# Moving the issue of the row-maximum DMA from ScalarE to SyncE in a four-layer transformer kernel

## The chip, the cores and the metric

The kernel runs on one core of one Trainium2 chip. The metric is the device time of one execution in microseconds; the kernel before took 1457.93 us (median of three runs, 1449.5 to 1459.25). The engines are named as the profile does: PE (TensorE), DVE (VectorE), ACT (ScalarE), POOL (GpSimd) and SP (SyncE, whose only work here is to issue DMAs).

## The reference

`x` is [8, 512, 128] in fp32. Four layers follow each other, each added to its input and normalised:

```python
x = _layernorm(x + _L0_attn_ref(x, Wqkv, Wproj))       # 16 heads of 8, RoPE, causal softmax, projection
x = _layernorm(x + _L0_ffn_ref(x, ...))                # mixture of 7 routed experts (top 2) and a shared one
x = _layernorm(x + _L1_attn_ref(x, Wq, Wk, Wv))        # 16 heads of 8, RoPE, full softmax, no projection
x = _layernorm(x + _L1_ffn_ref(x, ...))                # dense, 128 -> 512 -> 512 -> 512 -> 128
```

Inside an attention, per head: `scores = Q @ K.T / sqrt(8)`, softmax over keys, times V. Only the two attentions are touched by the change; both come from one function with `causal` on or off.

## The kernel before

**Tiling.** `attention` handles 8 batches of 512 tokens. The 16 heads of a batch are cut into 4 head groups of 4 heads, so an attention has G = 32 groups; group n belongs to batch b = n // 4 and is its number t = n % 4. A group has U units, 12 with the causal mask and 16 without; a unit is one score matmul tile of one head.

**Staging.** Q and K of a batch are projected, rotated and split into a high and a low part (`hi`, `lo`). SP then copies these into the buffers `kst[r]` and `qst[r]` (two of each, r = b % 2), where each head has 24 rows (8 high, 8 high, 8 low, in different order for Q and K) and Q has a 25th row, `KROWS`, for the negative row maximum. This copy is `stack(b)` (L295 to L311): 12 DMAs for K and 12 for Q. From batch 2 on it waits until the scores of batch b-2 are done (L299), since they read the same buffers, and for `hi` and `lo`.

**The loop over groups** (L558 to L569 on PE). In unit u of group n, PE computes `scores(n, u)`, then `maxima(n + 2, u)`, whose result gives the row maxima of a group two ahead, then some value matmuls of a finished tile, and `warm`, matmuls that only keep PE occupied. DVE reduces the maxima matmuls to row maxima `mx`. In one step of the group (step 3 with the mask, step 1 without) PE transposes `mx` of group n+1 ("maxT"); ACT copies the result into `mrow[n % 2]`, negated, one unit later (L406), and the row then goes by DMA into row `KROWS` of `qst` (L416). `scores(n, 0)` waits for that DMA (`s_mst`, L504). `maxima(n, 0)` of the first group of a batch waits for the whole stack of that batch (`s_kst`, `s_qst`, L517, L518). Each engine works through its own instructions in order, so what stands behind a waiting instruction waits too.

**ACT's work** (L437 to L449): the exponentials of the scores (three PSUM buffers, so scores can be three units ahead), `out_read` and the small read-outs, and the DMA of `mrow`, before which it waits for its own copy to end (L415).

**SP's work** (L313 to L321): the loads of x (causal attention only), `stack(0)`, then `ahead`, which in the second attention loads the weights of the dense layer behind it (10 DMAs, L1509), then `stack(1)` to `stack(7)`.

Of the kernel before, what the change touches and what calls it, by code (L numbers as in the profile page):

```python
# [4 lines left out]
F32 = mybir.dt.float32  # L5
# [6 lines left out]
P = 128  # L12
C = 128
B, T = 8, 512
QT = T // P
# [3 lines left out]
NG = H // HG  # L19
PARTS = 3  # L20
QUAD = 32
KROWS = 3 * D
# [212 lines left out]
def attention(nc, sems, x, x_dram, ident, maskw, weights, wproj, cos, sin, tag, ahead=None):  # L235
# [5 lines left out]
    G = B * NG  # L241
# [5 lines left out]
    with ExitStack() as ctx:  # L247
# [3 lines left out]
        def sbuf(name, shape, dt=F32):  # L251
            return ctx.enter_context(nc.sbuf_tensor(tag + name, shape, dt))


        qst = [sbuf(f"qst{r}", [P, NG, T], F32R) for r in range(2)]
# [10 lines left out]
        mrow = [sbuf(f"mrow{i}", [HG * QT, P], F32R) for i in range(2)]  # L266
# [17 lines left out]
        s_made, s_read, s_swap, s_turn, s_hi, s_lo = sems.made, sems.read, sems.swap, sems.turn, sems.hi, sems.lo  # L284
        s_kst, s_qst, s_mst, s_den, s_res, s_ln = sems.kst, sems.qst, sems.mst, sems.den, sems.res, sems.ln
# [6 lines left out]
        with nc.Block() as block:  # L292
            @block.sync
            def _(sp):
                def stack(b):  # L295

                    r = b % 2
                    if b >= 2:
                        sp.wait_ge(s_score, (b - 1) * NG * U)  # L299
                    for name, dst, s_dst, hi_rows, lo_rows in (("k", kst[r], s_kst[r], (D, 2 * D), (0,)),  # L300
                                                               ("q", qst[r], s_qst[r], (0, D), (2 * D,))):
                        sp.wait_ge(s_hi[name], b + 1)
                        for i in range(HG):
                            for row in hi_rows:
                                sp.dma_start(dst[QUAD * i + row:QUAD * i + row + D, :, :].bitcast(F32),
                                             hi[name][QUAD * i:QUAD * i + QUAD, :].bitcast(F32)).then_inc(s_dst, 16)
                        sp.wait_ge(s_lo[name], b + 1)
                        for i in range(HG):
                            for row in lo_rows:
                                sp.dma_start(dst[QUAD * i + row:QUAD * i + row + D, :, :].bitcast(F32),  # L310
                                             lo[name][QUAD * i:QUAD * i + QUAD, :].bitcast(F32)).then_inc(s_dst, 16)  # L311

                if causal:  # L313
                    for b in range(B):
                        sp.dma_start(x[:, QT * b:QT * b + QT, :], x_dram[b]).then_inc(s_load[b], 16)
                sp.wait_ge(s_ones, 2)
                stack(0)
                if ahead is not None:
                    ahead(sp)
                for b in range(1, B):  # L320
                    stack(b)  # L321

            def rope(eng, b, name, step):

# [20 lines left out]
            def _(pool):  # L345
# [9 lines left out]
                def hide(n, j):  # L355

                    k, (col, _) = sh.tile_of[j], sh.piece_of[j]
                    pool.wait_ge(s_exp, n * U + (k + 1) * HG)
                    diag = prob[k][:, :, col:col + P]
                    pool.affine_select(out=diag, in_=diag, compare_op=ALU.is_ge, fill=0.0, base=0,  # L360
                                       pattern=[[0, HG], [1, P]], channel_multiplier=-1).then_inc(s_mask, 1)
# [19 lines left out]
            @block.scalar  # L381
            def _(act):
                def read_out(name, n):

                    act.wait_ge(s_made[name], n + 1)
                    ps_x = ps_j[place[name, n][0]]
                    if name == "xT":
                        if n:
                            act.wait_ge(s_made["v"], n)
                        ins = act.activation(xT[:, :], ps_x[:, :], ACT.Copy)  # L390
                    elif name in "kq":
                        if n:
                            act.wait_ge(s_swap[name], n)
                            act.wait_ge(s_turn[name], 3 * n)
                        ins = act.activation(raw[name][:, :], ps_x[:, :], ACT.Copy)
                    elif name == "v":
                        if n < 2:
                            act.wait_ge(s_vinit, 4)
                        else:
                            act.wait_ge(s_pv, (n - 1) * NG * QT)  # L400
                        ins = act.activation(vst[n % 2][:, :, :, 0:D],
                                             ps_x[:, :].rearrange("p (j h d) -> p j h d", j=QT, h=H), ACT.Copy)
                    elif name == "maxT":
                        if n >= 2:
                            act.wait_ge(s_mst, (n - 1) * 16)
                        ins = act.activation(mrow[n % 2][:, :], ps_x[0:HG * QT, 0:P], ACT.Copy, scale=-1.0)  # L406
                    else:
                        assert name == "yT"
                        if n:
                            act.wait_ge(s_made["proj"], n)  # L410
                        ins = act.activation(yT[:, :], ps_x[:, :], ACT.Copy)
                    ins.then_inc(s_read[name], 1)
                    if name == "maxT":
                        b, t = divmod(n, NG)
                        act.wait_ge(s_read["maxT"], n + 1)  # L415
                        act.dma_start(qst[b % 2][KROWS:P:QUAD, t, :].bitcast(F32).rearrange("i (j q) -> i j q", j=QT),  # L416
                                      mrow[n % 2][:, :].bitcast(F32)).then_inc(s_mst, 16)

                def exponentials(n, u):

                    k, i = divmod(u, HG)
                    g = n * U + u
                    w = sum(w for _, _, w in sh.score[k])
                    act.wait_ge(s_score, g + 1)
                    if i == 0 and n:
                        act.wait_ge(s_pv, sh.tile_free(n - 1, k))
                    act.activation(prob[k][:, i, 0:w], ps_s[g % SB][:, 0:w], ACT.Exp, scale=float(D) ** -0.5)\  # L427
                        .then_inc(s_exp, 1)

                def out_read(n):  # L430

                    act.wait_ge(s_pv, (n + 1) * QT)
                    if n:
                        act.wait_ge(s_made["norm"], n)
                    act.activation(oT[:, :], ps_o[:, :], ACT.Copy).then_inc(s_oT, 1)  # L435

                for name, n in START:  # L437
                    read_out(name, n)
                for n in range(G):
                    for u in range(U):  # L440
                        exponentials(n, u)
                        if u == sh.out_at and n:
                            out_read(n - 1)
                        for name, m in sh.behind(n, u, 1):
                            if name not in ("norm", "proj"):
                                read_out(name, m)
                out_read(G - 1)
                if causal:
                    read_out("yT", B - 1)  # L449
# [1583 lines left out]
```

## Time and profile before

| | us |
|---|---|
| median of three runs | 1457.93 |
| the profiled execution, own time | 1459.25 |
| its span in the profile | 1457.5 |
| causal attention, group loop | about 73 to 443 |
| full attention, group loop | about 733 to 1150 |
| PE busy | 1224.3 |
| DVE busy | 923.8 |
| ACT busy | 791.2 |

A busy sum says how much an engine has to do, not what sets the end: several of these engines wait for each other within every group. The chain of work that ended last covers only the dense layer here, so for the attentions the timelines of the engines are the views to read.

### The profile page before, as it was taken

What the parts mean: (1) busy time and instruction counts of PE and PEld (TensorE: products, weight loads), DVE (VectorE), ACT (ScalarE), POOL (GpSimd) and SP (SyncE); (2) the same over time, 40 slices, a digit from 0 to 9 for tenths busy, and PEclk for the clock granted to TensorE, in tenths of its full rate; (3) what the DMA queues carried; (4) which work ended last, traced back from release to release, by engine and by line L of the source; (5) the groups of instructions that cost most, each with busy time, mean ns of one, the idle gap of its engine ahead of it and who ended that gap; (6) DMA issues with size and microseconds to landing.
All of it is one profiled execution on the core that took longest, in us unless ns stands there. A gap on an engine that the chain in (4) does not pass through costs nothing. (4 is left out here: it accounts for less than half of the span.)

```text
span 1457.5 us, 28689 instructions
## 1 busy us (share of the span) xinstructions
PE 1224.3 (84%) x10443; PEld 711.0 (49%) x10443; DVE 923.8 (63%) x2838; ACT 791.2 (54%) x1543; POOL 520.8 (36%) x476
## 2 busy tenths in 40 slices
PE   3399888888994976883499999999999959999996
PEld 1245444444443645761144344334343348888885
DVE  3367876678756592537488898888898251345443
ACT  1056655566564833433067677767677635555553
POOL 3225543555322674753303113113110014445452
PEclk9999999999896988995589999999999879999998
DMA  4502212321103103441712122132120000000000
GB/s 103 68 3 46 39 23 31 45 40 27 28 3 112 37 0 95 109 74 20 131 25 31 17 45 32 15 45 31 16 46 2 2 15 8 15 14 15 27 9 15
DMA packets 55948, 53.26 MB, mean 37 GB/s; under 512 B 8000, under 2 KB 38720, under 8 KB 55824
## 3 DMA queue, kind: packets, MB, share of 16 engines
q1 hardware_dynamic: 50528, 47.81, 17.1%
q0 software_dynamic: 3696, 2.76, 1.4%
q8 instruction: 77, 1.26, 0.4%
q10 hardware_dynamic: 1600, 1.05, 0.3%
q14 instruction: 47, 0.39, 0.1%
HBM read 15.74 MB, written 8.06 MB: 16 GB/s over the span
## 5 line engine op out<-in xcount | busy, mean ns | idle before, releaser
L427 ACT ACTIVATE a_prob<-a_ps_s 128x512 f32<-128x512 f32 (+1 forms) x896 | 466.5, 572 | 295.7 <-PE a_ps_s L508 272.5
L594 DVE TENSOR_REDUCE a_mx<-a_ps_m 128x1 f32<-128x512 f32 x512 | 329.2, 685 | 81.9 <-PE a_ps_m L523 80.0
L523 PE MATMUL a_ps_m<-a_kst,a_qst 24*128 24x512 f32 (+3 forms) x1024 | 278.4, 472 | 53.9 <-DMA a_qst<-a_lo_q 38.5
L591 DVE CUSTOM_DVE_ANT_0 a_junk<-a_ps_m,maskw 128x384 f32<-128x384 f32 (+3 forms) x512 | 227.3, 486 | 112.4 <-PE a_ps_m L523 112.0
L545 PE MATMUL a_ps_o<-a_prob,a_vst 128*32 128x256 f32 (+2 forms) x3840 | 279.5, 377 | 14.5 <-ACT a_oT L435 9.9
L508 PE MATMUL a_ps_s<-a_qst,a_kst 25*128 25x512 f32 (+3 forms) x1024 | 247.3, 457 | 22.7 <-ACT a_prob L427 13.7
L508 PEld LDWEIGHTS a_ps_s<-a_qst,a_kst 25*128 25x128 f32 x1024 | 108.9, 190 | 178.5 <-ACT a_prob L427 104.6
L459 PE MATMUL a_ps_s<-a_kst 128*32 128x256 f32 x2000 | 164.6, 403 | 3.6 <-ACT a_prob L427 3.5
L523 PEld LDWEIGHTS a_ps_m<-a_kst,a_qst 24*128 24x128 f32 x1024 | 124.4, 196 | 82.8 <-issue 53.3
L360 POOL TENSOR_SCALAR_AFFINE_SELECT a_prob<-a_prob 128x512 f32<-128x512 f32 x128 | 79.8, 635 | 228.7 <-ACT a_prob L427 228.7
L545 PEld LDWEIGHTS a_ps_o<-a_prob,a_vst 128*32 128x32 f32 x3840 | 85.1, 111 | 114.4 <-issue 62.6
L327 POOL TENSOR_TENSOR a_rot_k<-a_rot_k,sin_table 128x512 f32<-128x512 f32 x16 | 20.4, 1277 | 277.5 <-DVE a_rot_k L602 277.5
L1692 POOL TENSOR_TENSOR f_hid_lo<-f_gelu_h,f_hid_hi 128x512 fp32r<-128x512 f32 x64 | 83.1, 1298 | 101.4 <-ACT f_hid_hi L1655 101.4
L1730 PE MATMUL f_ps_h<-f_hid_hi,f_h_hi 128*128 128x512 f32 x256 | 103.2, 403 | 4.1 <-POOL f_hid_lo L1692 4.1
L1732 PE MATMUL f_ps_h<-f_hid_lo,f_h_hi 128*128 128x512 f32 x256 | 101.5, 396 | 0.0
L1731 PE MATMUL f_ps_h<-f_hid_hi,f_h_lo 128*128 128x512 f32 x256 | 100.7, 394 | 0.0
L1692 POOL TENSOR_TENSOR f_hid_lo<-f_gated_h,f_hid_hi 128x512 fp32r<-128x512 f32 x32 | 41.5, 1296 | 155.9 <-ACT f_hid_hi L1644 155.1
L459 PEld LDWEIGHTS a_ps_s<-a_kst 128*32 128x32 f32 x2000 | 64.5, 116 | 43.8 <-ACT a_prob L427 15.5
L1827 DVE SCALAR_TENSOR_TENSOR f_u<-f_th,f_ps_a 128x512 f32<-128x512 f32 x32 | 21.9, 683 | 56.4 <-ACT f_th L1639 56.4
L1730 PEld LDWEIGHTS f_ps_h<-f_hid_hi,f_h_hi 128*128 128x128 f32 x256 | 48.6, 190 | 16.1 <-POOL f_hid_lo L1692 6.6
L1732 PEld LDWEIGHTS f_ps_h<-f_hid_lo,f_h_hi 128*128 128x128 f32 x256 | 48.6, 190 | 11.1
L1731 PEld LDWEIGHTS f_ps_h<-f_hid_hi,f_h_lo 128*128 128x128 f32 x256 | 48.7, 190 | 10.1
(292 smaller groups left out, 1929.8 us busy)
## 6 DMA issues: line engine op xcount, KB each, us to landing
a_kst<-a_hi_k SPq DMA_DIRECT2D x128, 64.0 KB
a_qst<-a_hi_q SPq DMA_DIRECT2D x128, 64.0 KB
f_w<-in_L_ffn_W_dram SPq DMA_DIRECT2D x21, 256.0 KB
a_kst<-a_lo_k SPq DMA_DIRECT2D x64, 64.0 KB
a_qst<-a_lo_q SPq DMA_DIRECT2D x64, 64.0 KB
x_tiles<-in_L_attn_x_dram SPq DMA_DIRECT2D x8, 256.0 KB, 4.9
normed_rows_dram<-f_nrm SPq DMA_DIRECT2D x8, 256.0 KB, 2.3
f_hT_hi<-expert_sums_dram SPq DMA_DIRECT2D x4, 512.0 KB, 6.1
```

Source lines behind the costliest of these rows:

```text
L360: pool.affine_select(out=diag, in_=diag, compare_op=ALU.is_ge, fill=0.0, base=0, pattern=[[0, HG], [1, P]], channel_multiplier=-1).then_in ...
L427: act.activation(prob[k][:, i, 0:w], ps_s[g % SB][:, 0:w], ACT.Exp, scale=float(D) ** -0.5)\
L459: pe.matmul(ps_s[g % SB][VW * i:VW * i + VW, 0:2 * P], kst[r][:, t, VW * i:VW * i + VW].bitcast(F32), kst[r][:, t, 0:2 * P].bitcast(F32), ...
L508: last = pe.matmul(ps_s[g % SB][:, col:col + w], kst[r][lo_row:end, t, P * j:P * j + P], qst[r][lo_row:end, t, T - w:T], start=True, stop= ...
L523: last = pe.matmul(ps_m[g % MB][:, col:col + w], qst[r][lo_row:end, t, P * j:P * j + P], kst[r][lo_row:end, t, 0:w], start=True, stop=True)
L545: last = pe.matmul(ps_o[VW * i:VW * i + VW, end - w:end], vst[b % 2][:, j, HG * t + i, :], prob[k][:, i, col + at:col + at + w], start=(j ...
L591: ins = dve.tensor_tensor_reduce(junk[g % MB][:, col:col + w], bank[:, col:col + w], maskw[:, T - w:T], 1.0, -3.0e38, ALU.add, ALU.max, out)
L594: ins = dve.reduce_max(out, bank[:, col:col + w], AX.X)
L1692: pool.tensor_tensor(dst, src[:, :], hi.bitcast(F32), ALU.subtract).then_inc(s_lo, 1)
L1730: pe.matmul(out, w_hi[w][:, k, cols], hi, start=start, stop=False)
L1731: pe.matmul(out, w_lo[w][:, k, cols], hi, start=False, stop=False)
L1732: return pe.matmul(out, w_hi[w][:, k, cols], lo, start=False, stop=stop)
```

## The change

The DMA that takes the row maximum into `qst` is issued by SP in place of ACT. It gets a function of its own, `max_row`, which waits for ACT's copy. SP's order becomes: `stack(0)`, `max_row(0)`, `ahead`, and then, for each group n, `max_row(n + 1)`, followed by `stack(n // 4 + 1)` if n is the first group of its batch. ACT loses the wait for its own copy and the issue. Nothing else changes: the same DMAs move the same bytes to the same places.

```diff
+                def max_row(n):
+
+                    b, t = divmod(n, NG)
+                    sp.wait_ge(s_read["maxT"], n + 1)
+                    sp.dma_start(qst[b % 2][KROWS:P:QUAD, t, :].bitcast(F32).rearrange("i (j q) -> i j q", j=QT),
+                                 mrow[n % 2][:, :].bitcast(F32)).then_inc(s_mst, 16)
+
                 if causal:
                     for b in range(B):
                         sp.dma_start(x[:, QT * b:QT * b + QT, :], x_dram[b]).then_inc(s_load[b], 16)
                 sp.wait_ge(s_ones, 2)
                 stack(0)
+                max_row(0)
                 if ahead is not None:
                     ahead(sp)
-                for b in range(1, B):
-                    stack(b)
+                for n in range(G):
+                    if n + 1 < G:
+                        max_row(n + 1)
+                    if n % NG == 0 and n // NG + 1 < B:
+                        stack(n // NG + 1)
...
                     ins.then_inc(s_read[name], 1)
-                    if name == "maxT":
-                        b, t = divmod(n, NG)
-                        act.wait_ge(s_read["maxT"], n + 1)
-                        act.dma_start(qst[b % 2][KROWS:P:QUAD, t, :].bitcast(F32).rearrange("i (j q) -> i j q", j=QT),
-                                      mrow[n % 2][:, :].bitcast(F32)).then_inc(s_mst, 16)
```

## Rows read from the trace of the kernel before

**Rows 1.** The page, part 1: busy time, share of the span, instructions of each engine.
```profile
PE 1224.3 (84%) x10443; PEld 711.0 (49%) x10443; DVE 923.8 (63%) x2838; ACT 791.2 (54%) x1543; POOL 520.8 (36%) x476
```

**Rows 2.** Tile `a_mrow`: its DMA issue (ns min/median/max), who waited (us, times).
```profile
L416 ACTq DMA_DIRECT2D a_qst<-a_mrow x64: 542/543/607, 62.3 to 1144.5; - x64
...
  ACT a_prob L427: 21.1, 34
```

**Rows 3.** Timelines of ACT, then PE: start us, us, engine, line [idle before <-releaser].
```profile
166.57 0.25 ACT L406 ACTIVATE a_mrow<-a_ps_x 16x128 fp32r<-16x128 f32 x1
...
167.44 1.08 ACT L427 ACTIVATE a_prob<-a_ps_s 128x512 f32<-128x512 f32 x2 [0.62 <-ACT a_mrow L406]
...
176.52 0.25 ACT L406 ACTIVATE a_mrow<-a_ps_x 16x128 fp32r<-16x128 f32 x1
...
168.09 0.38 PE L508 MATMUL a_ps_s<-a_qst,a_kst 25*128 25x256 f32 x1 [0.58 <-ACT a_prob L427]
```

**Rows 4.** Timeline of SP, causal attention: stack DMAs (start us, us, times).
```profile
117.21 5.67 SPq L305 DMA_DIRECT2D a_kst<-a_hi_k  x8
...
162.27 6.63 SPq L305 DMA_DIRECT2D a_kst<-a_hi_k  x8
...
177.79 2.81 SPq L310 DMA_DIRECT2D a_qst<-a_lo_q  x4
...
310.60 5.73 SPq L305 DMA_DIRECT2D a_kst<-a_hi_k  x8
```

**Rows 5.** Windows of 1 us: busy per engine, PEclk, DMA share, GB/s at the end.
```profile
186.00:187.00 1.00, 0.30 (x1) 0.00 (x0) 0.00 (x0) 0.66 (x2) 0.00 (x0) 1.00 0.01 0
...
331.00:332.00 1.00, 0.64 (x12) 0.13 (x4) 0.96 (x7) 0.00 (x0) 0.13 (x1) 1.00 0.04 6
```

**Rows 6.** Timeline of PE, causal attention: first maxima matmul (L523) of a stack.
```profile
140.64 0.46 PE L523 MATMUL a_ps_m<-a_kst,a_qst 24*128 24x512 f32 x1 [0.48 <-issue]
...
187.78 0.47 PE L523 MATMUL a_ps_m<-a_kst,a_qst 24*128 24x512 f32 x1 [1.48 <-issue]
...
333.13 0.50 PE L523 MATMUL a_ps_m<-a_kst,a_qst 24*128 24x512 f32 x1
```

**Rows 7.** Full attention: timelines of SP, ACT (two) and PE, one window.
```profile
785.42 5.68 SPq L305 DMA_DIRECT2D a_kst<-a_hi_k  x8
...
789.33 0.25 ACT L406 ACTIVATE a_mrow<-a_ps_x 16x128 fp32r<-16x128 f32 x1
...
790.20 1.57 ACT L427 ACTIVATE a_prob<-a_ps_s 128x512 f32<-128x512 f32 x3 [0.62 <-PE a_ps_s L508]
...
811.75 0.50 PE L508 MATMUL a_ps_s<-a_qst,a_kst 25*128 25x512 f32 x1
...
810.00:811.00 1.00, 1.00 (x18) 0.33 (x10) 0.97 (x4) 0.74 (x2) 0.00 (x0) 1.00 0.05 8
```

**Rows 8.** Starts of both attentions: timelines of SP, ACT and PE.
```profile
43.73 5.63 SPq L305 DMA_DIRECT2D a_kst<-a_hi_k  x8
...
73.62 0.79 PE L508 MATMUL a_ps_s<-a_qst,a_kst 25*128 25x512 f32 x1 [7.07 <-DMA a_qst<-a_mrow]
...
96.91 0.49 PE L508 MATMUL a_ps_s<-a_qst,a_kst 25*128 25x512 f32 x1
...
702.58 0.44 SPq L1511 DMA_DIRECT2D f1w_w<-in_L_ffn_w_w_dram  x1
...
715.86 5.69 SPq L305 DMA_DIRECT2D a_kst<-a_hi_k  x8
...
725.28 0.27 ACT L406 ACTIVATE a_mrow<-a_ps_x 16x128 fp32r<-16x128 f32 x1 [31.80 <-PE a_ps_x L482]
...
758.65 0.50 PE L508 MATMUL a_ps_s<-a_qst,a_kst 25*128 25x512 f32 x1
```

**Rows 9.** Windows from group 4b+2's start to the next S: columns as rows 5.
```profile
139.80:162.30 22.50, 19.82 (x258) 10.12 (x258) 17.56 (x81) 14.45 (x32) 8.13 (x11) 1.00 0.01 3
...
284.60:310.60 26.00, 23.66 (x257) 12.05 (x257) 17.60 (x81) 13.47 (x30) 8.10 (x10) 0.81 0.01 2
```

## Prediction, made before the change was run

> **What bounds the kernel now.** I read the page first [rows 1]: PE is busy 84% of the span, ACT 54%, DVE 63%. None of these says what one queue's order costs, so I went on to the two attention stages, the only places that the diff touches. The line view of the moved DMA [rows 2] shows 64 issues of 0.54 us on ACT, one per head group, and who waits for the small copy ahead of it: the next exponential, 34 times, 21.1 us in all. The ACT timeline of one group [rows 3] shows the shape: copy at 166.57, its end at 166.82, next exponential at 167.44, that is 0.62 us after the copy's end; PE's next score matmul then waits 0.58 us for ACT.
>
> The SP timeline of attention 0 [rows 4] is the view that decides. Before the change SP does one thing: it stacks K and Q of the next batch, 24 DMAs of 64 KB, 12 for K and 12 for Q. For batch 3 they run from 162.27 to 180.60, which is 18.3 us of issue (about 0.7 us each). Call S the start of a batch's first stack DMA; it is when the scores of the group before have let go of the buffers, so S is also the start of group 4b. The same pattern stands six times in attention 0 and six times in attention 1. Stack b+1 is due at the first maxima matmul of group 4b+2, because the maxima run two groups ahead. The one-microsecond windows [rows 5] show the DMA share down to 0.01 at 186 for the stack with S = 162.27, 5.4 us after the last issue; PE's first maxima matmul comes at 187.78 [rows 6], after idling, while DVE and ACT are dry as well. So in attention 0, the causal one, the stack is already late. Of the six, four have this gap on PE, with the first maxima matmul between S+23.4 (140.64, for S = 117.21) and S+25.5 (187.78), mean S+24.5; only two, the first of them S = 310.60 with 333.13, had landed in time, at S+22.5. An undisturbed group takes 9.95 us from copy to copy (166.57 to 176.52), so two groups leave no room for a later start.
>
> In attention 1 a group lasts longer. S = 785.42, the DMA share is down to 0.05 at 810, and group 4b+2's first score matmul runs at 811.75, S+26.3, with no gap [rows 7]; the pattern stands six times. With the 1.8 us from drained (186) to used (187.78) of attention 0, and its S+22.5 to S+25.5, the stack has a slack of 1 to 4 us here.
>
> **The change, part by part.**
>
> *Removed from ACT:* one wait for its own copy and one DMA issue per group: 0.62 us x 64 = 39.7 us of ACT's time [rows 2, 3]. It shortens the kernel only where ACT sets the pace. In the groups 4b and 4b+1 the next thing on the path is the stack, so nothing is gained there. What counts are groups 4b+2 and 4b+3 of seven batches and all four of the last: 18 in each attention. In attention 0 PE waits 0.58 us for ACT behind the copy, so the bounds are 0 and 0.62, and I take 0.5 as nearly all of it shows as a PE wait: -9 us. In attention 1 the exponential behind the issue came after a score matmul, not after the copy [rows 7]; bounds 0 and 0.62 again, and by that row 0.15: -3 us. Together -12 us.
>
> *Moved: where stack b+1 may start.* In the new SP order, max_row(4b+1) stands ahead of stack(b+1). SP therefore cannot begin the stack at S; it first waits until ACT has copied maxT of group 4b+1. That copy starts at 166.57 = S+4.3 (attention 0) and 789.33 = S+3.9 (attention 1) [rows 3, 7], ends 0.25 later, then SP issues its small DMA (not seen on SP before; between 0.54, its issue on ACT, and 0.7, that of a stack DMA: I take 0.7, with 0.1 for the wake-up). The stack starts at S+5.35 in attention 0, S+4.95 in attention 1. The landing is set by the transfer, not by the issue, in the four batches where PE idled, so it shifts rigidly.
>
> *Added behind the stack:* max_row(4b+2). Its copy is ready at 176.52 = S+14.3, but SP is in the middle of the stack and gets to it at S+22.8 at the earliest (S+5.35+17.4). PE's scores of group 4b+2 wait for it, and in PE's order the maxima, values and warming matmuls of that group and all that comes later stand behind them; ACT, DVE and POOL wait for those. It lands right behind the stack. So the score matmul (0.5 us) that used to run before the gap comes after it.
>
> *Attention 0, six stacks:* for the four late ones 5.35+0.5 = 5.85 each, 23.4; for the two in time 5.35 less a slack of up to 1.5, 4.5 each. Sum +32 us. The lower bound is a landing that follows the last issue, as at S = 310.60 (18.3 us of issue end at about 329, the DMA share is 0.04 by 331 [rows 5], so 2.5 us later): S+5.35+17.4+2.5+1.8 = S+27.05 in all six, against a mean of 23.9 before, +19.
>
> *Attention 1, six stacks:* from first stack DMA to first use I take the 24.5 of attention 0 (22.5 to 25.5; the row of 785.42 gives about 25.5). New first score: S+4.95+24.5 = S+29.5 against S+26.3: +3 each, +18 us. Lower bound 0 (S+26.7 by the issue alone), upper 6 x 5 = 30.
>
> *The starts.* In attention 0, SP used to issue stack(1) at 43.73 right after stack(0), and the small DMA of group 0, issued at 62.3 on ACT's queue [rows 2], was not seen by PE until 73.62, when that traffic had drained [rows 8]: a wait of 7.1 us. Now stack(1) comes only after max_row(1), so group 0 starts 7.1 us earlier (66.5); but stack(1) is first issued 5.35 after that, at 71.9 instead of 43.73, and is usable at 71.9+24.5 = 96.4, where group 2 used to start at 96.91 and would have been at 89.8. Net 0. In attention 1 the weight loads (702.58 to 715.86, 13.3 us of SP) move behind max_row(0), whose copy was at 725.28, and stack(1), 715.86 before, behind those and behind max_row(1) [rows 8]. The loads run from 726.3 to 739.6, stack(1) starts at 740.3 and is usable at 764.8, against a start of group 2 at 758.65: +6 us, less something because stack(0) no longer shares the DMA engines with the loads. I take +5, between 0 and 10.
>
> *The clock.* PE idles longer in each batch. The windows view [rows 9] gives its price: the two groups behind the gap took 22.5 and 21.6 us where PE hadn't stood long and the granted clock was 1.00 (2.4 GHz), but 23.1, 24.6 and 26.0 at mean clocks of 0.93, 0.86 and 0.81 (part of it at the half level, 1.2 GHz); the first and the last of these five are in the rows. A gap thus costs 2.5 us more on average. Newly gapped in attention 0: the start and the three stacks that had little or no gap, 10 us; in attention 1 the gaps are short: 2 us more. Bounds 0 and 35 (all 14 places as the 26.0 row). I take +12.
>
> *A page's rule against this.* The trace shows PE waiting behind SP's order. The Trainium skill, DMA: Bandwidth & Descriptors, section "Issuing engines are not separate DMA queues", says that DMAs of all issuing engines run on the same 16 DMA engines and that the choice of issuer saves only the sequencer's time, usually small. By that alone the sum would be the -12 us of ACT. Rows 4 agree that the time at stake is the sequencer's, but SP's 18.3 us per stack are not small, and an order with waits in it is more than issue time.
>
> **Sum:** +32 +18 +0 +5 +12 -12 = +55 us. The profiled execution took 1459.25 us (span 1457.5), the median is 1457.93. 1459.25+55 = 1514; against the median 1513. I predict 1514, slower by 3.8%.
>
> **Rivals.**
> 1. *Attention 1 absorbs it.* Landing follows the last issue. Then +19 (attention 0), 0 (attention 1), +3 starts, +6 clock, -12: +16 us, 1475. For: the batch at 310.60. Against: the stacks of 162.27 and 785.42 drained 5 to 7 us behind their last issue [rows 5, 7], so the transfer sets the landing. 12%.
> 2. *The clock costs most.* All 14 gaps like the 26.0 row: 4 us instead of 2.5 or less, +35 in place of +12: 1537, up to 1550 with the upper bound of attention 1. 10%.
> 3. *Faster: ACT's relief reaches the path in every group.* This needs PE and DVE to work on ahead while the stack is late, which in-order PE can't do. Price -39.7 us: 1420. It decides if first maxima of group 4b+2 come no later than S+24 in attention 0; the issue alone, 5.35+17.4 = 22.8 plus a drain of 2.5, is against it. 3%.
> 4. *Nothing measurable.* Late stacks as in rival 1 with 0.62 saved in every one of the 36 groups that count (-22) : +6, 1465. 3%.
>
> **From these to the numbers.** The forecast (both attentions stall for the late stack) has 72%, its own range 1488 to 1540. The whole range, 1478 to 1545, takes in most of rival 2 and some of rival 1. A difference under 1% (14.6 us) is about what a measurement of this kernel cannot tell from none. Faster: rival 3, 0.03. Within 1%: rival 4 and part of rival 1, 0.08. Slower: 0.89.
>
> **What would show it.** Each step has a row of its own in the new profile: SP's first stack DMA of a batch some 5 us behind the scores that free the buffer, straight behind a small one; PE waiting for the DMA that fills a_qst from a_mrow or a_lo_q once per batch, 12 to 14 times, of 6 to 8 us in attention 0 and 3 to 5 in attention 1; no exponential waiting for a_mrow; more half-clock stretches right behind each gap; copy to copy under 9.95 us in undisturbed groups. Wrong if the stack lands in time despite its start, or if the groups between gaps shrink by more than 0.6 us.

## Result: 3.1% slower, and where the time went

The changed kernel took 1500.82 us (median of four, 1495.87 to 1503.41) against 1455.03 us before (now the median of four runs), a ratio of 1.031 with a 95% interval of 1.026 to 1.036. The forecast was 1514, range 1478 to 1545: the way and the size are right, and it was some 13 us too high. The profiled execution took 1501.69 us with a span of 1500.0, 42.5 more than the span before.

The page after, part 1 (answers to rows 1):
```profile
PE 1239.8 (83%) x10443; PEld 726.8 (48%) x10443; DVE 921.8 (61%) x2838; ACT 788.9 (53%) x1543; POOL 521.6 (35%) x476
```
PE's busy sum grew by 15.5 us with the same number of instructions, while its mean granted clock fell from 0.917 to 0.891; DVE, ACT and POOL hardly moved. The rest of what grew is waiting. The line view of tile `a_mrow`, after (answers to rows 2; the issue is now SP's, and who waited follows: us, times):
```profile
L317 SPq DMA_DIRECT2D a_qst<-a_mrow x64: 520/531/573, 61.9 to 1187.7; - x64
...
  PEld a_ps_s L514: 72.4, 14
  PE a_ps_s L514: 67.4, 14
```
No exponential waits for `a_mrow` any more, but PE's first score matmul of a group does, 14 times, 67.4 us in all: once for each of the seven stacks of both attentions, 4.3 to 7.2 us each in the causal one (41.1 in all) and 0.2 to 5.8 in the full one (26.3). One of them, as rows 4 and 6 showed it before. SP's timeline after (start us, us; the x4 on L317 merges four issues with the waits between them):
```profile
139.01 33.69 SPq L317 DMA_DIRECT2D a_qst<-a_mrow  x4
172.82 5.69 SPq L305 DMA_DIRECT2D a_kst<-a_hi_k  x8
...
187.06 2.79 SPq L310 DMA_DIRECT2D a_qst<-a_lo_q  x4
189.90 37.47 SPq L317 DMA_DIRECT2D a_qst<-a_mrow  x4
```
ACT's timeline and PE's around it:
```profile
171.91 0.25 ACT L417 ACTIVATE a_mrow<-a_ps_x 16x128 fp32r<-16x128 f32 x1
172.07 0.57 ACT L433 ACTIVATE a_prob<-a_ps_s 128x512 f32<-128x512 f32 x1
...
181.46 0.25 ACT L417 ACTIVATE a_mrow<-a_ps_x 16x128 fp32r<-16x128 f32 x1
```
```profile
198.41 0.79 PE L514 MATMUL a_ps_s<-a_qst,a_kst 25*128 25x512 f32 x1 [7.18 <-DMA a_qst<-a_mrow]
```
The stack starts 0.66 us after the copy of row 9 has ended (172.16 to 172.82, the row's own issue lies between), not when the scores let go of the buffers. Row 10 is copied at 181.46 but SP reaches it at 189.90. PE has nothing for 7.18 us. The exponential now follows the copy at once (172.07; it was 0.62 us behind the copy's end in rows 3), and copy to copy is 9.55 us, not 9.95.

Windows before (first two) and after (us, busy of PE, PEld, DVE, ACT, POOL, granted clock, DMA share, GB/s): the restart of a group, from its first scores to its copy, and the same 384 us of the causal loop.
```profile
333.10:337.30 4.20, 4.20 (x78) 2.48 (x81) 3.41 (x13) 3.17 (x7) 0.63 (x1) 1.00 0.02 4
66.00:450.00 384.00, 333.84 (x4137) 179.61 (x4136) 267.66 (x1248) 216.00 (x480) 154.81 (x188) 0.94 0.18 28
```
```profile
190.00:198.40 8.40, 1.23 (x6) 0.93 (x5) 0.00 (x0) 0.00 (x0) 0.00 (x0) 0.50 0.44 52
198.40:205.10 6.70, 6.69 (x77) 3.35 (x81) 3.76 (x15) 3.24 (x7) 0.64 (x1) 0.60 0.01 2
66.00:450.00 384.00, 321.26 (x3791) 173.21 (x3793) 253.43 (x1175) 197.06 (x441) 147.54 (x176) 0.86 0.20 31
```
From 190 to 198.4 almost nothing but the DMA engines is at work. The granted clock is at its half level there (0.50, 1.2 GHz) and still 0.60 on average over the restart, and the work that takes 4.2 us at full clock takes 6.7. It was 6.6 to 7.0 behind all seven gaps of the causal attention. Not all of this is new: in three batches of the kernel before, behind PE's gaps of 1.4 to 1.8 us, the copy came 5.7 to 6.9 us after the first maxima.

**The sum, measured.** The copies of the row (L406, L417) are one mark per group, 32 in each attention, so the intervals between them split the difference:

| part | recorded | measured |
|---|---|---|
| six stacks, causal, clock with it | +32 +10 | 132.9 - 88.3 = +44.6 |
| six stacks, full, clock with it | +18 +2 | 106.3 - 84.3 = +22.0 |
| the two starts | 0 +5 | -2.3 and -2.5 |
| all other groups (ACT's relief, recorded alone) | -12 | -2.7 and -15.7 |
| sum | +55 | +43.3 (spans: +42.5) |

The stack parts are the sums of the six intervals that hold a stack's landing (copy 4b+2 to copy 4b+3). The start of the full attention includes 1.6 us by which the stretch from the last copy of the causal attention to the first of the full one was shorter. The other groups hold the relief together with what the clock does behind a restart, so they are not the relief by itself; e2 below is closer to that.

### The profile page after: what moved, and what is told of

It reads as the page before. It is cut to its first block and busy times, and to the rows that moved or that the text cites. A ratio compares the mean times of both kernels' runs of the same rounds, so it can differ in the third digit from the quotient of the medians.

```text
span 1500.0 us, 28689 instructions
## 1 busy us (share of the span) xinstructions
PE 1239.8 (83%) x10443; PEld 726.8 (48%) x10443; DVE 921.8 (61%) x2838; ACT 788.9 (53%) x1543; POOL 521.6 (35%) x476
## 5 line engine op out<-in xcount | busy, mean ns | idle before, releaser
L529 PE MATMUL a_ps_m<-a_kst,a_qst 24*128 24x512 f32 (+3 forms) x1024 | 284.1, 480 | 43.8 <-DMA a_qst<-a_lo_q 36.8
L514 PE MATMUL a_ps_s<-a_qst,a_kst 25*128 25x512 f32 (+3 forms) x1024 | 246.4, 464 | 76.9 <-DMA a_qst<-a_mrow 67.4
L551 PE MATMUL a_ps_o<-a_prob,a_vst 128*32 128x256 f32 (+2 forms) x3840 | 286.6, 387 | 2.9 <-ACT a_oT L441 2.1
L465 PE MATMUL a_ps_s<-a_kst 128*32 128x256 f32 x2000 | 169.8, 414 | 0.0
L529 PEld LDWEIGHTS a_ps_m<-a_kst,a_qst 24*128 24x128 f32 x1024 | 129.1, 200 | 72.1 <-issue 40.4
L465 PEld LDWEIGHTS a_ps_s<-a_kst 128*32 128x32 f32 x2000 | 68.7, 119 | 35.4 <-issue 7.3
```

What stands on the lines that cost most here:

```text
L465: pe.matmul(ps_s[g % SB][VW * i:VW * i + VW, 0:2 * P], kst[r][:, t, VW * i:VW * i + VW].bitcast(F32), kst[r][:, t, 0:2 * P].bitcast(F32), ...
L514: last = pe.matmul(ps_s[g % SB][:, col:col + w], kst[r][lo_row:end, t, P * j:P * j + P], qst[r][lo_row:end, t, T - w:T], start=True, stop= ...
L529: last = pe.matmul(ps_m[g % MB][:, col:col + w], qst[r][lo_row:end, t, P * j:P * j + P], kst[r][lo_row:end, t, 0:w], start=True, stop=True)
L551: last = pe.matmul(ps_o[VW * i:VW * i + VW, end - w:end], vst[b % 2][:, j, HG * t + i, :], prob[k][:, i, col + at:col + at + w], start=(j ...
```

## Experiments

Theory A: the loss is SP's order, in which the stack starts late. Theory B: it is that the rows share SP's hardware queue with the stacks. Ratios are to the kernel before, run beside each on the same chip. The experiments and the changed kernel ran on several chips, so between them the ratios are the safer comparison.

**e1, only the lateness.** To the kernel before:
```diff
                 stack(0)
+                sp.wait_ge(s_read["maxT"], 1)
                 if ahead is not None:
                     ahead(sp)
                 for b in range(1, B):
+                    sp.wait_ge(s_read["maxT"], (b - 1) * NG + 2)
                     stack(b)
```


> The kernel before, with the maximum rows still issued by ACT; SP only waits, ahead of each stack, for the same copies that it waits for in the changed kernel. It has the late stacks and not the relief of ACT nor the row queued behind the stack. Theory A (the late start of the stack is the loss): about 4.4 us later in each of 12 stacks less the slack, +33 to +40 us in the causal attention and +5 to +15 in the full one, 1495 to 1510. Theory B (the loss comes from the rows sharing SP's hardware queue with the stacks, and not from when the stack starts): within 10 us of the kernel before.

1502.48 us, ratio 1.037 (1.028 to 1.046), +53 us: the whole loss, with no row on SP. From first to last copy, +32 us in the causal attention and +16 in the full one. Theory B falls. PE's timeline of e1 at the same batch:
```profile
191.61 0.50 PE L510 MATMUL a_ps_s<-a_qst,a_kst 25*128 25x512 f32 x1
197.88 0.76 PE L525 MATMUL a_ps_m<-a_kst,a_qst 24*128 24x512 f32 x1 [5.77 <-issue]
```
Here the scores run ahead of the gap, since ACT's row is there, and the maxima (L525) wait for the stack. The gap is there all the same.

**e2, only the relief.** ACT's wait and DMA are taken out and nothing issues them; the scores wait for `s_read["maxT"]`. So the kernel leaves the row maximum out of the softmax; that row of the Q buffers is set to 0 once.
```diff
                     ins.then_inc(s_read[name], 1)
-                    if name == "maxT":
...
-                        act.dma_start(qst[b % 2][KROWS:P:QUAD, t, :].bitcast(F32).rearrange("i (j q) -> i j q", j=QT),
-                                      mrow[n % 2][:, :].bitcast(F32)).then_inc(s_mst, 16)
```


> The kernel before without the DMA of the maximum rows: neither ACT nor SP issues it, row KROWS of the Q buffers is 0 throughout and the scores wait for ACT's copy instead (this leaves the row maximum out of the softmax). SP's order is that of before, so this is ACT's relief by itself, plus a first group that waits for no DMA. Recorded view (relief on the path 0.5 us a group in 18 groups of the causal attention, 0.15 in the full one): -12 us, and -7 us for the first wait. The trace after points to 0.56 us in every one of 31 groups of the full attention: -17 there, -5 to -9 in the causal one, -7 for the start: 1425 to 1432.

1421.63 us, ratio 0.981 (0.975 to 0.987), -28 us. It was expected at 1425 to 1432, so the gain is a little larger. In the full attention -20.8 us between first and last copy, in the causal one -14.1. Of the 14.1, 7.3 are the first interval (15.78 before, 8.44 here), in which group 0 of the kernel before waits for its DMA to land; that isn't ACT's relief. So the relief was worth some 21 of the 28 us, where the prediction gave it 12, and most of it lies in the full attention. The landing of the row and its packets are gone too in e2; e8 below, which has them, comes out the same.

**e3 and e5, one attention at a time.** `if not causal: return` (e3) or `if causal: return` (e5) at the head of `max_row`, and ACT's issue kept for that attention.

> The changed kernel in the causal attention, the kernel before in the full one (rows issued by ACT there). By the recorded sum the causal attention has +33 of +55 us; by the trace after it has +38 of +43. Theory A with a larger relief in the full attention expects 1492 to 1498, that is within 6 us of the changed kernel. If the two attentions shared the loss as the recorded sum has it, 1487.

> The kernel before in the causal attention, the changed one in the full attention only. The trace after has the full attention 5 us longer than before from first to last copy, the recorded sum 22 us (18 stacks, 5 start, 2 clock, -3 relief). Theory A with the larger relief (0.57 us in each group that isn't waiting for a stack): +3 to +8 us on the kernel before. The recorded sum: +22.

e3 took 1492.46 us, ratio 1.029 (1.022 to 1.036), +42 us; e5 1461.2 us, ratio 1.0075 (1.004 to 1.011), +11. The causal attention carries four fifths of the loss or more: the two add up to 53 us where the changed kernel lost 46, within the intervals. The full one is under the recorded +22 and above the +3 to +8 expected of e5: by its trace, one of the shorter runs, +5 between first and last copy, with seven waits of PE for the row, 29.4 us in all, and the relief against them.

**e6, the stack one row later.**
```diff
-                    if n % NG == 0 and n // NG + 1 < B:
+                    if n % NG == 1 and n // NG + 1 < B:
                         stack(n // NG + 1)
```


> The changed kernel with the stack of the next batch one row later in SP's order: after row 4b+2 in place of row 4b+1, so it starts about one group period later (9.6 us in the causal attention, 12.5 in the full one). If the landing shifts rigidly with the start and PE stands until it has landed (theory A), each of seven stacks in the causal attention adds 9.6 us and each in the full one 12.5 less what slack is left (up to 3): 67 + 70 = +125 to +155 on the changed kernel, 1625 to 1655. If part of a late start is made up by a faster transfer or by work that PE has in hand, less than +80.

1663.85 us, ratio 1.149 (1.143 to 1.156): +163 us on the changed kernel (some 170 by the ratios), above the +125 to +155 expected. That is 11.6 to 12.2 per stack for a start 9.6 or 12.5 us later (a mean of 11). By the traces it is 8.7 a stack in the causal attention (from first to last copy 464.1 us against 403.1) and 14.6 in the full one (526.6 against 424.2). Taken together lateness is paid in full, once there is no slack left, and a bit more; why the full attention pays more than the 12.5 wasn't followed up.

**e7, the other way round: the stack ahead of row 4b+1.**
```diff
                 for n in range(G):
+                    if n % NG == 0 and n // NG + 1 < B:
+                        stack(n // NG + 1)
                     if n + 1 < G:
                         max_row(n + 1)
-                    if n % NG == 0 and n // NG + 1 < B:
-                        stack(n // NG + 1)
```


> The changed kernel with the two swapped: the stack stands ahead of row 4b+1. The stack then starts at S as in the kernel before, and what waits is the row. Theory A (the cost is SP's order, whichever stands behind): scores of group 4b+1, due at S+9.9 (causal) or S+13.1 (full), run at about S+24.5, and group 4b+2 one group period after that, at S+34 or S+37.5 against S+29.5 in the changed kernel: +4.5 and +8 in each of seven, so +70 to +95 on the changed kernel, 1570 to 1595. If a row were free to pass the stack's traffic, this kernel would be faster than the changed one.

1619.49 us, ratio 1.119 (1.110 to 1.127), +119 on the changed kernel (some 127 by the ratios), more than the +70 to +95 expected. Who waited for the row's DMA in e7, and the first such wait on PE's timeline:
```profile
  PE a_ps_s L514: 169.6, 14
```
```profile
86.97 0.79 PE L514 MATMUL a_ps_s<-a_qst,a_kst 25*128 25x512 f32 x1 [11.07 <-DMA a_qst<-a_mrow]
```
The waits are 102 us longer than in the changed kernel, of 111 us between the spans of the two traces (1610.8 and 1500.0); PE's busy sum is 6.9 us larger (1246.7), at a mean clock of 0.873 instead of 0.891. With the two in one queue, either order costs: the row is due before the stack ends, and the stack has to start before the row is ready.

**e4 and e8, order by due time.** The stack starts at S; row 4b+1 goes between K high and K low. Row 4b+2 goes between Q high and Q low in the causal attention of e4, and behind Q low elsewhere and everywhere in e8. The weight loads go behind stack 1. The loop of e8, where `max_row(k_rows)` is called in `stack` between K high and K low:
```diff
                 stack(0)
                 max_row(0)
-                if ahead is not None:
-                    ahead(sp)
-                for n in range(G):
...
+                for b in range(B):
+                    done = NG * b + 1
+                    if b + 1 < B:
+                        stack(b + 1, k_rows=(done,), end_rows=(done + 1,))
+                        done += 2
+                    if b == 0 and ahead is not None:
+                        ahead(sp)
+                    for n in range(done, min(NG * b + NG + 1, G)):
+                        max_row(n)
```


> All rows issued by SP as in the changed kernel, but SP's order goes by due time: K high parts of the stack at S, then row 4b+1, K low, Q high, row 4b+2 (in the full attention after Q low), Q low; stack 1 directly behind row 0, and the weight loads behind stack 1. Theory A: the stack is no longer late, the rows land before they are due, and ACT's relief is all gained: 1420 to 1440. Theory B (the row behind a stack's traffic in the same queue is what costs): the scores of groups 4b+1 or 4b+2 still wait 3 to 8 us each, 1470 to 1510.

> e4_between with one row moved: in the causal attention too, row 4b+2 stands behind Q low, at the stack's end, as in the changed kernel; the stack still starts at S and row 4b+1 still goes between the K parts. It isolates the row behind the stack. Recorded view: 0.5 us each where the stack is late anyway, 1 to 1.5 at the others, so +3 to +8 us on e4_between. A rival: the row's small packets wait long behind the stack's, 3 us or more each, +20.

e4 took 1424.88 us, ratio 0.982 (0.976 to 0.989); e8 1420.04 us, ratio 0.982 (0.977 to 0.987). Both beat both kernels and reach e2, where the DMA isn't made at all. SP's timeline of e8, and PE's waits for the row:
```profile
150.41 6.79 SPq L307 DMA_DIRECT2D a_kst<-a_hi_k  x8
157.25 0.56 SPq L327 DMA_DIRECT2D a_qst<-a_mrow  x1
157.86 2.80 SPq L315 DMA_DIRECT2D a_kst<-a_lo_k  x4
```
```profile
PE a_ps_s L526 <- DMA a_qst<-a_mrow: 10.1, 11, 2.9
```
The row slips in between two stretches of the stack at 157.25 without holding it up, and PE waits 10.1 us for rows where the changed kernel had 67.4. A row behind an on-time stack (e8 against e4) costs nothing that could be measured, against +3 to +8 expected. In the full attention e4 and e8 are the same code, and from first to last copy their traces differ there by 5.9 us (404.0 and 398.1), so a few us can't be told from nothing.

**e9 and e10, what else is in the late kernel.** e9 is e2 with the two waits of e1. e10 is the changed kernel with row 4b+2 between Q high and Q low:
```diff
+                for b in range(B):
+                    done = NG * b + 1
+                    if b + 1 < B:
+                        max_row(done)
+                        stack(b + 1, q_rows=(done + 1,))
+                        done += 2
...
```


> e2_relief_only with the SP waits of e1_late_stack: stacks late, ACT relieved, and no row DMA from any queue (the row maximum is left out of the softmax, as in e2). The changed kernel had +40 us in the causal attention against +32 for e1, although ACT is relieved in it. If the difference is SP's issue of the row (0.53 us ahead of each stack) and the row behind the stack (0.5 us of score matmul behind the gap, and a restart with nothing in hand), this run lacks both: +28 to +34 in the causal attention from first to last copy, and 8 to 15 us under the changed kernel in all. If the relief itself makes the gaps costlier (ACT and PE reach the wait sooner and the clock falls for longer), it is within 4 us of the changed kernel.

> The changed kernel with one row moved: row 4b+2 goes between Q high and Q low instead of behind the stack; row 4b+1 still stands ahead of it, so the stack is as late as in the changed kernel. Q low must not wait for row 4b+2, which is copied about 9.6 us (causal) or 12.5 us (full) after row 4b+1, while SP reaches that place 14.5 us after it. It takes away only the row behind the stack: 3 to 8 us under the changed kernel. The late start alone then gives 1492 to 1498.

e9: 1499.27 us, 1.032 (1.027 to 1.038). e10: 1501.06 us, 1.033 (1.028 to 1.038). Neither differs from the changed kernel (1.031), so the 8 to 15 us and the 3 to 8 us expected of them did not show. Their single traces are shorter than that of the changed kernel in the causal attention (391 and 400 us from first to last copy against 403), but the timed medians don't bear it out; the row's issue and its place behind the stack may be worth a few us, within the intervals. What e9 does show: with the stack on time the same change to ACT's queue was worth 28 us (e2), with the stack late it brought the ratio from 1.037 (e1) to 1.032, some 7 us, and the intervals overlap. And with it in, lateness costs some 75 us (ratios 1.032 against 0.981), not the 53 that e1 shows without it. The two don't simply add. That fits the second case in e9's expectation, that the relief makes the gaps costlier; no run shows how.

## Why the prediction held, point by point

- **The stack starts late and PE stands for it in both attentions: right** in place and cause. There are 14 waits of PE, and e1 alone reproduces the loss. The single waits are more uneven than recorded: 4.3 to 7.2 us in the causal attention for "6 to 8", 0.2 to 5.8 in the full one for "3 to 5". "So it shifts rigidly" held within a few us: the time from first stack DMA to first use was 20.8 to 25.6 us after the change in the causal attention (recorded 22.5 to 25.5) and 21.9 to 26.4 in the full one (recorded 24.5), and e6 moved the stack one group later and got all of it back as time. With the clock, the terms 32+10 and 18+2 measured 44.6 and 22.0.
- **The clock: right in size per gap, its total not measured.** The recorded 2.5 us a gap is 2.4 to 2.8 at the restarts, in all seven gaps of the causal attention. Over the two groups behind a gap it is 2.7 on average: the third copy came 28.1 to 29.9 us after the first scores (mean 28.6), against 25.9 after the first maxima of 333.13 at full clock in the kernel before. No run separates the +12 from the stack terms.
- **The relief of ACT: mis-sized**, -12 recorded, -18.4 measured in the changed kernel's other groups and some -21 in e2, and wrong in its split. The step that failed is "In attention 1 the exponential behind the issue came after a score matmul, not after the copy; ... by that row 0.15". The row of 790.20 in rows 7 has [0.62 <-PE a_ps_s]; I read the name and not the number. An issue isn't counted as busy, so ACT's own 0.54 us (885.49) shows as idle time, and whatever semaphore came last gets the name. The 0.62 us is the same as in rows 3 and was on the path of each undisturbed group: copy to copy went from 13.69 to 13.13 us in the full attention (0.56) but only from 9.86 and 9.94 to 9.65 and 9.55 in the causal one (0.2 to 0.4, where 0.5 was recorded). A second step failed with it: "In the groups 4b and 4b+1 the next thing on the path is the stack, so nothing is gained there". The 13.69 and 13.13 us are intervals from copy 4b to copy 4b+1, and in the new order that copy is what the stack waits for, so what group 4b saves brings the stack forward. ACT's timeline in the full attention, before and then after:
```profile
885.21 0.25 ACT L406 ACTIVATE a_mrow<-a_ps_x 16x128 fp32r<-16x128 f32 x1
885.49 0.54 ACTq L416 DMA_DIRECT2D a_qst<-a_mrow  x1
886.08 1.57 ACT L427 ACTIVATE a_prob<-a_ps_s 128x512 f32<-128x512 f32 x3 [0.62 <-PE a_ps_s L508]
...
898.88 0.25 ACT L406 ACTIVATE a_mrow<-a_ps_x 16x128 fp32r<-16x128 f32 x1
```
```profile
923.49 0.25 ACT L417 ACTIVATE a_mrow<-a_ps_x 16x128 fp32r<-16x128 f32 x1
923.65 1.52 ACT L433 ACTIVATE a_prob<-a_ps_s 128x512 f32<-128x512 f32 x3
...
936.63 0.25 ACT L417 ACTIVATE a_mrow<-a_ps_x 16x128 fp32r<-16x128 f32 x1
```
- **The starts: mis-sized**, +5 recorded, -4.8 measured. The 7.1 us wait at 73.62 went, as said, and stack 1 of the causal attention was in use at 91.75, not 96.4: its first DMA went out at 70.94 and it took 20.8 us where 24.5 were recorded. In the full attention the step that failed is "The loads run from 726.3 to 739.6": their issue took 8.5 us (764.18 to 772.69), not the 13.3 of before, and was over before the copy of row 1 ended (773.43). So it was that copy and not the loads that stack 1 waited for. SP's timeline after:
```profile
763.58 0.55 SPq L317 DMA_DIRECT2D a_qst<-a_mrow  x1
764.18 0.45 SPq L1517 DMA_DIRECT2D f1w_w<-in_L_ffn_w_w_dram  x1
...
771.98 0.71 SPq L1519 DMA_DIRECT2D f1w_w3s<-in_L_ffn_w_s_dram  x1
773.45 0.57 SPq L317 DMA_DIRECT2D a_qst<-a_mrow  x1
774.07 5.72 SPq L305 DMA_DIRECT2D a_kst<-a_hi_k  x8
```
- **The row behind the stack** was given 0.5 us a batch in the +32; e8 and e10 find nothing measurable, and 2 us in all could not be told from nothing.
- **The rivals.** Rival 1 (the landing follows the last issue, the full attention absorbs it) is out: that attention has seven waits and its stacks cost 22 us. Rival 2 (the clock at its worst in all gaps) isn't what happened in the causal attention: counted as above, the batch of 284.61 before, the 26.0 row, took 30.4 us, and only one of the seven after came near it (29.9); the others took 28.1 to 28.7. Rival 3 (the relief reaches the path everywhere) isn't what happened, but its -40 had a real part of some -21 (e2).
- **The page's rule.** e8 against e2 shows what choosing another issuer is worth once no wait stands in the wrong place: 1420.04 us with the DMA on SP, 1421.63 with none at all (both a ratio of 0.98), so ACT's issue time is saved and nothing that could be measured is paid for it. The Trainium skill, DMA: Bandwidth & Descriptors, "Issuing engines are not separate DMA queues", says that issuing DMAs on several engines at once saves only the time that the sequencer needs to start them. e8 agrees. But the order of a queue costs more than issue time: the waits ahead of the stacks cost 53 us in e1.

## What to carry to other kernels

Before a DMA moves to another engine's queue, write that queue's order down with the time at which each entry is ready and the time at which it is due; a wait for something small ahead of a long series of issues delays the whole series, and where the series was due with no slack, as in the causal attention here, the delay was paid by all engines and some more by the clock. If the entries interleave in time, cut the long series and put the small ones in at their due times: the same move that cost 3.1% then gained 1.8%. An idle gap on an engine that issues DMAs is to be read by its length, whatever releaser is named.

## What was not expected of the hardware

The issue time of the same DMAs on SP is not fixed. The ten weight loads took 13.3 us to issue right behind a stack's 24 DMAs (702.58 to 715.86 in rows 8), one of them 6.5 us, and 8.5 us where only a row was just ahead of them (764.18 to 772.69). What makes the difference isn't shown: in e4 they began 2.7 us behind a stack's last issue (732.11), with a mean DMA share of 0.52 in between, and took 8.3 us (734.79 to 743.09). And a small DMA on an idle SP costs 0.52 to 0.57 us to issue, the same as on ACT (0.54), so what counts is its place in the order.
